# First feed-forward: the subtraction of the magic numbers of x and h on GpSimd instead of VectorE, from the third turn on

## What was changed

From the third turn of the first feed-forward on, POOL does the subtraction. It waits until `sum` of both is there, subtracts for x in one instruction and then multiplies x; then it subtracts for h in two instructions of 352 columns and multiplies h. DVE's instruction on `sum` counts the step up by two in its place. Whoever next writes `magic` (ACT, at the end DVE) also waits for the subtraction of the turn before. The second feed-forward stays as it was, but for the added waits and counts.

```
+X_GRIDS, H_GRIDS = (2, None), (2, None)
...
+            def subtract_magic(q, s, cols, ready):
+                nc.gpsimd.tensor_tensor(q.grid[:, s, cols], q.sum[:, cols], q.magic[:, cols], ALU.subtract).then_inc(ready, 1)
...
                 def x_rescale(b, s, it):
                     if base or not first(b, 2):
                         pool.wait_ge(f_xT_filled, b + base - 1)
+                    n = pool_grids(base, b, X_GRIDS)
+                    if n is not None:
+                        pool.wait_ge(xquant.step, QSTEPS * (b + base + 1))
+                        subtract_magic(xquant, s, slice(0, NT * C), xquant.grid_ready)
+                        pool.wait_ge(xquant.grid_ready, n + 1)
                     rescale(xquant, b + base, s)
...
                     elif not base:
+                        n = pool_grids(base, b, H_GRIDS)
+                        if n is not None:
+                            pool.wait_ge(hquant.step, QSTEPS * (b + base + 1))
+                            for j in range(NT):
+                                subtract_magic(hquant, s, slice(I * j, I * j + I), hquant.grid_ready)
+                            pool.wait_ge(hquant.grid_ready, NT * (n + 1))
                         rescale(hquant, b + base, s)
...
-            def magic(q, n):
+            def magic(q, n, grids=None):
 
                 act.wait_ge(q.step, QSTEPS * n + QEXPS)
+                if grids is not None and not first(grids, 1):
+                    act.wait_ge(q.grid_ready, grids)
                 nc.scalar.activation(q.magic[:, :], q.exps[:, :], ACT.Copy, scale=MAGIC_MUL, bias=MAGIC_ADD).then_inc(q.magic_ready, 1)
...
-            def round_fp4(*jobs, magic_here=()):
+            def round_fp4(*jobs, magic_here=(), by_pool=(), after_pool={}):
...
                 for q, s, n in jobs:
                     dve.wait_ge(q.magic_ready, n + 1)
-                    nc.vector.tensor_tensor(q.sum[:, :], q.odd[:, :], q.magic[:, :], ALU.add).then_inc(q.step, 1)
+                    nc.vector.tensor_tensor(q.sum[:, :], q.odd[:, :], q.magic[:, :], ALU.add).then_inc(q.step, 2 if q in by_pool else 1)
                 for q, s, n in jobs:
+                    if q in by_pool:
+                        continue
                     dve.wait_ge(q.step, QSTEPS * n + QEXPS + 1)
                     nc.vector.tensor_tensor(q.grid[:, s, :], q.sum[:, :], q.magic[:, :], ALU.subtract).then_inc(q.step, 1)
```

More of the change, by code:

```diff
@@ L332, in __init__ @@
                 self.ready = sem(f"{n}_ready")
+                self.grid_ready = sem(f"{n}_grid_ready")
         class NormBuffers:
@@ L445, in halved, with pool_grids, grids_before @@
             return base and isinstance(b, int) and b == LAST
+        def pool_grids(base, b, skipped):
+            skip = skipped[1 if base else 0]
+            if skip is None or halved(base, b) or first(b, skip):
+                return None
+            return grids_before(base, b, skipped)
+        def grids_before(base, b, skipped):
+            of_first = 0 if skipped[0] is None else NB - skipped[0]
+            n, skip = (of_first, skipped[1]) if base else (0, skipped[0])
+            return n if skip is None or first(b, skip) else b - skip + n
         def alone(b):
@@ L602, in h_rescale @@
                         pool.wait_ge(hquant.step, QSTEPS * (b + base + 1))
+                        n = pool_grids(base, b, H_GRIDS)
+                        if n is not None:
+                            subtract_magic(hquant, s, slice(0, I), hquant.grid_ready)
+                            pool.wait_ge(hquant.grid_ready, NT * n + 1)
                         rescale_half(0, s, h_half_ready)
+                        if n is not None:
+                            subtract_magic(hquant, s, slice(I, NT * I), hquant.grid_ready)
                         if first(b, WHOLE_BEFORE):
@@ L698, in h_magic @@
                     if not alone(b):
-                        magic(xquant, b + base + ALONE)
-                        magic(hquant, b + base)
+                        magic(xquant, b + base + ALONE, grids_before(base, b + ALONE, X_GRIDS))
+                        magic(hquant, b + base, NT * grids_before(base, b, H_GRIDS))
                 def x_sums(b, s, it):
@@ L915, in round_fp4 @@
                         dve.wait_ge(q.step, QSTEPS * n + QEXPS)
+                        if q in after_pool and not first(after_pool[q], 1):
+                            dve.wait_ge(q.grid_ready, after_pool[q])
                         nc.vector.tensor_scalar(q.magic[:, :], q.exps[:, :], MAGIC_MUL, MAGIC_ADD, ALU.mult, ALU.add).then_inc(q.magic_ready, 1)
@@ L983, in quantise_half @@
                 dve.wait_ge(last_step, done + 6)
+                if j == 0:
+                    dve.wait_ge(q.grid_ready, NT * grids_before(NB, LAST, H_GRIDS))
                 nc.vector.tensor_scalar(q.magic[:, cols], q.exps[:, cols], MAGIC_MUL, MAGIC_ADD, ALU.mult, ALU.add).then_inc(last_step, 1)
@@ L1015, in round_x @@
                     elif first(b, ahead):
-                        round_fp4((xquant, s, b + base), magic_here=(xquant,))
+                        round_fp4((xquant, s, b + base), magic_here=(xquant,), after_pool={xquant: grids_before(base, b, X_GRIDS)})
                 def quantise_both(b, s, it):
@@ L1030, in round_both @@
                         return
+                    by_pool = [q for q, ahead_by, skipped in ((xquant, ahead, X_GRIDS), (hquant, 0, H_GRIDS))
+                               if pool_grids(base, b + ahead_by, skipped) is not None]
                     if alone(b):
-                        round_fp4((hquant, s, b + base), magic_here=(hquant,))
+                        round_fp4((hquant, s, b + base), magic_here=(hquant,), by_pool=by_pool,
+                                  after_pool={hquant: NT * grids_before(base, b, H_GRIDS)})
                     else:
-                        round_fp4((xquant, (s + ahead) % FFN_UNROLL, b + base + ahead), (hquant, s, b + base))
+                        round_fp4((xquant, (s + ahead) % FFN_UNROLL, b + base + ahead), (hquant, s, b + base), by_pool=by_pool)
                 def gate_up(j):
```

## What the kernel has to compute

```
def fp4_quant_dequant(x):
    xb = x.reshape(shape[:-1] + (shape[-1] // BLOCK, BLOCK))
    scale = jnp.max(jnp.abs(xb), axis=-1, keepdims=True) / 6.0
    scale = jnp.maximum(scale, jnp.float32(1e-12))
    xn = xb / scale
    idx = jnp.searchsorted(_MID, jnp.abs(xn))
    q = _GRID[idx] * jnp.sign(xn) * scale
    return q.reshape(shape)

def _L0_ffn_ref(x, w_gate, w_up, w_down):
    gate = fp4_linear(x, w_gate)
    y = fp4_linear(x, w_up)
    h = jax.nn.silu(gate) * y
    return fp4_linear(h, w_down)

x = x + 0.5 * _L0_ffn_ref(_layernorm(x), w_gate, w_up, w_down)
x = x + _L0_attn_ref(_layernorm(x), Wq, Wk, Wv, Wo, bo)
x = x + 0.5 * _L0_ffn_ref(_layernorm(x), w_gate, w_up, w_down)
```

## Where the time went without the edit

| | before |
|---|---|
| median of 3 runs (lowest to highest) | 478.17 us (473.1 to 479.55) |
| span of the profiled execution | 474.9 us |
| PE busy | 398.1 us (84%) |
| DVE busy | 417.4 us (88%) |
| ACT busy | 318.4 us (67%) |
| POOL busy | 261.4 us (55%) |
| 75 to 90 us (loop of the first feed-forward): DVE, PE, ACT, POOL busy | 14.44, 12.76, 12.36, 10.45 of 15.00 us |
| 90 to 105 us (woven with the attention): DVE, PE, ACT, POOL busy | 14.90, 13.34, 12.12, 7.59 of 15.00 us |
| length of one turn in the loop (`xq_grid` at 68.11 us to `xq_grid` at 74.71 us) | 6.60 us |

### One profiled run, no edit

One profiled execution on the slowest core, in us unless ns is written; L12 is line 12 of the kernel. 1 busy time (PEld: TensorE's weight loads), 2 busy tenths in 40 slices (PEclk: granted clock), 3 DMA queues, 4 the chain that ended last, 5 costly groups with the idle time before them and its releaser, 6 DMA issues.

```text
span 474.9 us, 12583 instructions
## 1 busy us (share of the span) xinstructions
PE 398.1 (84%) x3510; PEld 287.8 (61%) x3518; DVE 417.4 (88%) x1132; ACT 318.4 (67%) x861; POOL 261.4 (55%) x494
## 2 busy tenths in 40 slices
PE   1769888988977999899889988889998768888886
PEld 0336566756764677676667666666554456656665
DVE  4999999999889989989888988888757999999994
ACT  4677888887634777777767777766762466666743
POOL 6565666564425767767667776655750443333331
PEclk9998999999999999999999999999799999999999
DMA  7887000002554554455444455540000000000001
GB/s 218 242 132 134 5 0 0 2 0 82 141 138 127 150 150 130 126 150 145 125 122 130 131 134 149 129 126 4 3 1 2 1 24 12 22 22 22 22 16 40
DMA packets 38441, 39.32 MB, mean 83 GB/s; under 512 B 1789, under 2 KB 35453, under 8 KB 36093
## 3 DMA queue, kind: packets, MB, share of 16 engines
q1 hardware_dynamic: 38397, 38.79, 31.3%
HBM read 21.91 MB, written 10.49 MB: 68 GB/s over the span
## 4 chain that ended last, share of the span: by engine, by line
PE 29%; issue 24%; DVE 19%; ACT 11%; DMA 10%; POOL 5%; ACTq 1%; POOLq 0%; DVEq 0%; SPq 0%
DMA q_stack<-nmT 10%; PE bank L1349 5%; PE bank L1376 5%; ACT probs L811 4%; PE bank L1316 3%; PE bank L1293 2%; PE bank L1380 2%; PE bank L1203 2%; DVE f_h L1042 2%; ACT hq_magic L688 2%; POOL hq_out L564 2%; DVE hq_normed L899 2%; PE bank L1154 2%; PE bank L1406 2%; PE bank L1204 2%
## 5 line engine op out<-in xcount | busy, mean ns | idle before, releaser
L1086 DVE TENSOR_REDUCE nm<-bank 128x2 f32<-128x512 f32 (+1 forms) x192 | 126.6, 682 | 21.2 <-PE bank L1316 18.7
L811 ACT ACTIVATE probs<-bank 128x512 f32<-128x512 f32 x192 | 109.4, 607 | 41.7 <-PE bank L1349 40.9
L640 POOL TENSOR_SCALAR_AFFINE_SELECT probs<-probs 128x256 f32<-128x256 f32 (+1 forms) x192 | 90.5, 485 | 62.3 <-ACT probs L811 59.9
L1349 PE MATMUL bank<-q_stack,k_stack 75*128 75x256 bf16 (+1 forms) x512 | 74.6, 250 | 16.3 <-DMA q_stack<-nmT 9.6
L1316 PE MATMUL bank<-k_stack,q_stack 127*128 127x256 bf16 (+1 forms) x512 | 73.2, 246 | 1.5 <-DVE nm L1086 1.5
L1349 PEld LDWEIGHTS bank<-q_stack,k_stack 75*128 75x128 bf16 x512 | 37.6, 98 | 35.8 <-ACT probs L811 14.7
L1203 PE MATMUL bank<-wguT,f_xT 128*128 128x352 f32 x128 | 52.4, 492 | 6.2 <-ACT f_xT L734 4.0
L1234 PE MATMUL bank<-wdT,f_hT 128*128 128x128 f32 (+1 forms) x384 | 53.4, 275 | 1.4 <-ACT f_hT L752 1.4
L1234 PEld LDWEIGHTS bank<-wdT,f_hT 128*128 128x128 f32 (+1 forms) x384 | 49.9, 192 | 6.5 <-issue 0.9
L741 ACT ACTIVATE f_silu<-bank 128x352 f32<-128x352 f32 x64 | 29.2, 456 | 30.6 <-PE bank L1204 30.4
L1204 PE MATMUL bank<-wguT,f_xT 128*128 128x352 f32 x128 | 48.7, 463 | 0.0
(11 more groups left out here) (152 smaller groups left out, 925.4 us busy)
## 6 DMA issues: line engine op xcount, KB each, us to landing
q_stack<-q_parts SPq DMA_DIRECT2D x16, 576.0 KB
k_stack<-k_parts SPq DMA_DIRECT2D x16, 576.0 KB
q_parts<-qk_parts SPq DMA_DIRECT2D x16, 192.0 KB, 2.1
k_parts<-qk_parts SPq DMA_DIRECT2D x16, 192.0 KB, 2.4
v_stack<-zeros_bf SPq DMA_DIRECT2D x1, 2048.0 KB, 10.5
k_parts<-qk_parts SPq DMA_DIRECT2D x16, 128.0 KB, 2.3
out_dram<-x_all SPq DMA_DIRECT2D x15, 128.0 KB, 1.8
q_stack<-mask_q SPq DMA_DIRECT2D x1, 1664.0 KB
```

The lines of the kernel that those rows point to most:

```text
L640: nc.gpsimd.affine_select(out=v, in_=v, compare_op=ALU.is_ge, fill=0.0, base=0, pattern=[[0, heads], [1, P]], channel_multiplier=-1).then_ ...
L811: nc.scalar.activation(probs[:, c, :], ps[:, :], ACT.Exp, scale=SCALE).then_inc(done, 1)
L1086: nc.vector.tensor_reduce(nm[:, j, h0:h0 + n], ps[:, :].rearrange("p (h k) -> p h k", h=n), AX_X, ALU.max, negate=True).then_inc(done, 1)
L1349: last = nc.tensor.matmul(ps[:, w * n:w * n + w], k_stack[0:SROWS, s, HG * g + h, k0:k0 + P], q_stack[0:SROWS, s, HG * g + h, q0:T], start ...
```

## On the chip

The edit cost 2.6% of the run time.

| | before | after |
|---|---|---|
| median of 4 runs each (lowest to highest) | 477.09 us (473.1 to 479.55) | 489.01 us (488.03 to 492.42) |
| ratio, with its 95% interval | | 1.0256 (1.0212 to 1.0301) |
| profiled execution, span | 474.9 us | 490.6 us |
| start of `hq_sum` of the first, tenth and sixteenth sequence | 27.21, 87.46, 135.06 us | 27.20, 93.92, 149.23 us |
| first `hq_sum` of the second feed-forward | 366.44 us | 381.59 us |

The kernel became slower by 11.9 us in the median. Some kernels of this study have executions more than 1.5% above their own fastest one, which the ratios leave out and the medians count. The profiled pair is 15.7 us apart, more than the medians.

A forecast was written before the change was run, and what follows sets the result against it. VectorE was taken to set the loop turn of the first feed-forward, with GpSimd holding it up. Losses of 4 to 10 us (loop) and 1 to 5 us (woven turns), middle 9 over 478.2, gave 487 us, range 477 to 496.

The forecast's parts named there:

- VectorE sets the turn, and the two engines hold each other up: First feed-forward loop: VectorE, busy 14.44 of 15 us, sets the 6.60 us turn; its scales and normed values wait for GpSimd.
- the 0.64 us: First feed-forward loop: VectorE's time per turn from `xq_grid` to the next `f_h`, expected to be gained and lost again.
- A turn of 7.1 to 7.7 us, 4 to 10 us over nine turns: First feed-forward loop: each turn grows by 0.5 to 1.1 us, costing 4 to 10 us over nine turns.
- Three instructions more on GpSimd, 2.2 us, so its work of a turn, 6.8 us, is over the turn before: First feed-forward loop: the subtractions raise GpSimd's work per turn from 4.6 to 6.8 us, over the old 6.60 us turn.
- VectorE alone would have a turn of 5.96 us: First feed-forward loop: without its subtractions, 0.64 us, VectorE by itself would need 5.96 us a turn instead of 6.60.
- The outcome on the other side: Strongest opposing case: x leaves GpSimd as early, h subtractions fill unneeded gaps, VectorE keeps 0.64 us in 14 turns: 469 us.
- Another 1 to 5 us in the woven turns: Five turns woven with the attention, where GpSimd's x product already lies in the chain: a further loss of 1 to 5 us.
- the two terms: Whole kernel: losses of 4 to 10 us in nine loop turns and 1 to 5 us in five woven turns, middle given as 9.

## Afterwards

### Why the prediction was right where it was, and what it missed

The main cause of the 11.9 us: subtracting ahead of its own products, GpSimd starts its product of h so late that it runs when VectorE comes to the normed value of x. VectorE's instruction is then held until that product ends; it took 1.22 us instead of 0.36 in eight turns in a row. With that product alone replaced by tiny instructions of equal length, and all else of the change kept, the turn (the time from one sequence to the next) fell from 7.43 to 6.69 us, beside 6.60 us before, and the nine turns of the loop took 61.16 us, against 66.72 with the change and 60.25 before: 5.6 of the 6.5 us lost there. The rest came in the turns woven with the attention. For the whole kernel that experiment says less: its ratio to before was 0.9999 (0.9927 to 1.0071), on three of ten runs, while the medians of all runs were 483.2 and 477.96 us.

- *VectorE sets the turn, and the two engines hold each other up.* Right. The prediction expected the scale and the normed value to wait for GpSimd's stream and VectorE to lose again what it gets. Measured from start to start: 0.27 us lost at the scale, 0.88 at the normed value. Of the 0.64 us only 0.32 were won where the subtractions had stood, since VectorE's sum of h was held too (0.76 us instead of 0.53) and waited 0.10 us longer for its magic numbers. The Trainium skill's page "SBUF — State Buffer", section "Who interferes with whom", says that a VectorE instruction with two inputs in SBUF, beside a GpSimd instruction that reads SBUF, or a `tensor_scalar` in a two-port mode, shares a port pair with GpSimd, that the one that starts first keeps it to its end, and that a reduction never contends on this chip. By that rule the normed value, the sum and the scale can be held and the maximum cannot: the trace agrees (1.22, 0.76 and 0.65 us; the maximum of h kept its 0.87 us beside running subtractions). No run shows whether the scale ran in such a mode.
- *A turn of 7.1 to 7.7 us, 4 to 10 us over nine turns.* Right: 7.43 us, and 6.5 us over nine turns (the first two grew by only 0.42 and 0.08 us).
- *Three instructions more on GpSimd, 2.2 us, so its work of a turn, 6.8 us, is over the turn before.* The size was right: 0.67 and 1.66 us. As a cause it is the smaller part. With subtractions and products all replaced by tiny instructions the row of GpSimd, nearly without a pause, gave a turn of 6.60 to 6.75 us: this cancels the relief, and the loss on top comes from the hold.
- *VectorE alone would have a turn of 5.96 us, and 469 us in the best case.* Missed. With the subtraction left out on both engines the turn was still 6.2 to 6.3 us and the kernel took 474.97 us against 479.11 (ratio 0.9976, 0.9925 to 1.0027, so no gain that is clear of noise). The product of x then falls on VectorE's sum of h, which grew from 0.53 to 0.91 us. The outcome on the other side, by which 0.64 us were to be kept in 14 turns, was not to be had at all: over the loop and the woven turns this kernel was 3.3 us ahead of the one before, not 9.
- *Another 1 to 5 us in the woven turns.* Too small for the profiled run, which lost 7.7 us there. Two things are in it. GpSimd's subtraction of x stands on the chain that ended last, ahead of its product of x, with 0.75 us a turn: an estimated 3.0 us at four turns. With x alone moved, at full clock, these four turns grew by 0.53 to 0.73 us each and the stage by 2.8 us; with h alone moved, also at full clock, the stage grew by 3.1 us. The other is TensorE's granted clock, of which the prediction says nothing: it fell to 0.50 in two stretches, worth 3.4 us in that run, and without them the loss is 4.3 us, inside the term. What made it fall is open: with x alone moved TensorE paused longer ahead of the same step (2.31 us against 1.81) and the clock stayed at 1.00. How much of this each of the other runs had is open too; their spans were 2.9 to 4.4 us shorter at higher mean clocks, which fits.
- *487 us in all, with 477 to 496 as the range.* 489.01 us. The middles of the two terms, 7 and 3 us, add up to 10 us and not to the 9 that the forecast used. That the time came so near is in part luck: the slow clock was not thought of, and the relief, taken too large, does not show in the sum, since the turn had been taken as a range and not built up from it. The forecast itself was 1.8% over the time of before, and that the change stays within 2% had been held a little likelier (0.49) than what came (0.46).

Not tried: the same work with the product of h ahead of the point where it collides, or behind the normed value. That this would save the change is not shown; leaving the subtractions out altogether was worth 1 us by the ratio and 4 us by the medians.

### What to carry to other kernels

Moving work between VectorE and GpSimd moves also everything behind it on GpSimd: look in the timeline at which VectorE instruction the pushed one will run beside, and add the hold before counting the relief. A hold shows in no wait: compare the duration of a small instruction with its usual one, and see whether its end matches that of an instruction on the other engine. To tell a held engine from a full one, replace the suspected instruction by tiny ones of equal total length. Compare the stretch that the edit touches, from start to start: the attention, untouched here, took 229.2 to 234.7 us in the eight profiled executions, which is as much as most of the effects looked for.

### What the runs showed of the hardware

- A GpSimd instruction does not hold VectorE by its length alone. A power of 128x2 takes 0.69 us where nothing disturbs it, but six of them in one row each turn (4.65 us) held neither the scale (0.16 us) nor the normed value (0.36 us) that started beside them. Subtractions of two times 352 columns (1.66 us) held the scale to their end. The page of the Trainium skill named above speaks of the pair as held for the whole instruction; for these small ones the measurement says otherwise.
- The hold goes both ways: GpSimd's power of 128x2 in the layer norm took 1.30 us on average in the changed kernel's loop, where it starts beside VectorE's normed value of h, and 0.69 us in the loop of the kernel whose subtractions and products were all tiny, where it starts beside nothing large.
- Moving x alone cost 2.1% and h alone 2.7%, both together 2.6% (their intervals overlap, but the two alone would add up to 4.8%): holds do not add up, since each shifts where the next one falls. With h alone the turn was 7.65 us, longer than the 7.43 us with both.
